# Four lanes of a transformer kernel: program order by summed round lengths instead of one round each

**Profile.** How to read it: one execution, slowest core, us unless ns; L and a number is a source line. 1 busy time by engine, 2 the same in 40 slices (tenths; PEclk the granted TensorE clock), 3 DMA queues, 4 the chain that set the end, 5 groups by cost and what they waited for, 6 DMA issues and landing times.

```text
span 3506.0 us, 58694 instructions
## 1 busy us (share of the span) xinstructions
PE 2876.1 (82%) x21827; PEld 2249.4 (64%) x21827; DVE 2199.3 (63%) x7008; ACT 1789.0 (51%) x4471; POOL 1317.6 (38%) x1400
## 2 busy tenths in 40 slices
PE   4779999999999999956878957788768778587886
PEld 2358888888888888844656545575446565365654
DVE  4346666666666666646656775567766567755676
ACT  4644544544454445434555645655546556356564
POOL 2434433433343343428261044721182520547110
PEclk9579999999999999977988868998879898798997
DMA  1000000000000000020000000000000000000000
GB/s 28 1 1 1 2 1 1 1 2 1 1 1 2 1 1 1 1 69 1 1 1 1 1 13 1 1 1 1 7 7 1 1 1 1 12 1 1 1 1 7
DMA packets 18909, 15.83 MB, mean 5 GB/s; under 512 B 2880, under 2 KB 17344, under 8 KB 18624
## 3 DMA queue, kind: packets, MB, share of 16 engines
q1 hardware_dynamic: 18624, 12.07, 1.2%
HBM read 9.97 MB, written 2.10 MB: 3 GB/s over the span
## 4 chain that ended last, share of the span: by engine, by line
PE 23%; POOL 11%; DVE 10%; ACT 9%; DMA 1%; issue 1%; SPq 0%; POOLq 0%; DVEq 0%
ACT work L910 4%; PE psum L1162 3%; POOL work L996 3%; PE psum L857 3%; POOL work L1000 3%; DVE work L784 3%; ACT work L1196 2%; PE psum L1154 2%; PE psum L1170 2%; POOL work L989 2%; POOL work L990 2%; PE psum L859 1%; PE psum L812 1%; PE psum L1043 1%; PE psum L848 1%
## 5 line engine op out<-in xcount | busy, mean ns | idle before, releaser
L626 POOL TENSOR_TENSOR a_turn<-a_turn,a_raw 128x544 f32<-128x544 f32 (+1 forms) x384 | 441.8, 1161 | 806.1 <-DVE a_raw L559 806.0
L410 PE MATMUL psum<-a_state 128*128 128x136 f32 x3072 | 414.3, 287 | 0.5 <-DVE a_state L565 0.5
L415 PE MATMUL psum<-a_raw 128*128 128x136 f32 x3072 | 406.1, 283 | 5.8 <-DVE a_raw L559 5.8
L410 PEld LDWEIGHTS psum<-a_state 128*128 128x128 f32 x3072 | 381.9, 194 | 29.8 <-issue 28.8
L415 PEld LDWEIGHTS psum<-a_raw 128*128 128x128 f32 x3072 | 374.3, 191 | 39.4 <-issue 28.2
L498 ACT ACTIVATE a_turn<-a_state 128x544 f32<-128x544 f32 (+1 forms) x320 | 182.0, 580 | 353.2 <-DVE a_state L565 351.7
L559 DVE SCALAR_TENSOR_TENSOR a_raw<-a_state,psum 128x544 f32<-128x544 f32 x384 | 275.1, 719 | 113.9 <-PE psum L410 109.8
L728 POOL TENSOR_TENSOR small<-small,minus_half 128x2 f32<-128x2 f32 x144 | 99.7, 694 | 641.7 <-DVE small L722 640.8
L565 DVE SCALAR_TENSOR_TENSOR a_state<-psum,a_turn 128x544 f32<-128x544 f32 x320 | 229.9, 722 | 115.9 <-PE psum L415 68.2
L1196 ACT ACTIVATE work<-work,small 128x128 f32<-128x128 f32 (+1 forms) x512 | 190.7, 445 | 174.4 <-DVE small L1227 174.4
L910 ACT ACTIVATE work<-work,small 128x128 f32<-128x128 f32 (+1 forms) x512 | 218.2, 510 | 106.2 <-DVE small L958 106.2
(11 more groups left out here) (244 smaller groups left out, 6712.3 us busy)
## 6 DMA issues: line engine op xcount, KB each, us to landing
stream<-in_x SPq DMA_DIRECT2D x4, 512.0 KB, 6.2
x<-in_x SPq DMA_DIRECT2D x16, 128.0 KB, 2.2
out<-x SPq DMA_DIRECT2D x16, 128.0 KB, 1.8
b_wqkv<-in_b_wqkv SPq DMA_DIRECT2D x2, 768.0 KB, 5.4
f_w<-in_f_w SPq DMA_DIRECT2D x2, 341.0 KB, 6.1
b_rope<-in_b_rope SPq DMA_DIRECT2D x2, 256.0 KB, 4.3
b_wo<-in_b_wo SPq DMA_DIRECT2D x2, 256.0 KB, 5.9
d_w<-in_d_w SPq DMA_DIRECT2D x2, 256.0 KB, 2.8
```

The lines of the kernel that those rows point to most:

```text
L410: mm = pe.matmul(out_of(j), st[:, j, 0:P], st[:, j, :], start=True, stop=True)
L415: mm = pe.matmul(out_of(j), diff[:, j, 0:P], diff[:, j, :], start=True, stop=True)
L626: pool.tensor_tensor(lin[:, :, columns], part[:, :, columns], diff[:, :, columns], ALU.subtract).then_inc(*did("pool.lin"))
```

**Timings so far.**

| what | value |
|---|---|
| median of 3 runs | 3527.67 us (3526.05 to 3539.5) |
| the profiled execution's own time | 3507.38 us |
| its span | 3506.0 us |
| mean granted clock of PE in it | 0.891 of full speed |
| busy share of the span: PE, PEld, DVE, ACT, POOL | 82%, 64%, 63%, 51%, 38% |

**Computes.**

```
x = x + ln(nystrom_attention(ln(x)))       # first part of the kernel
x = x + ln(local_ffn(ln(x)))               # second part, two layers of:
      # h = shift(x); q,k,v = h@wqkv; q,k = rope(l2norm(q)), rope(l2norm(k))
      # x += softmax(q k' in a window of 64) v @ wo       (8 heads of 64)
      # h = ln(shift(x)); a,g = h@w1+b1; x += (a*gelu(g))@w2+b2
x = x + ln(causal_attention(ln(x)))        # second part, 16 heads of 8, softmax with distance bias
x = x + ln(experts(ln(x)))                 # second part, top 2 of 8 experts of rank 64
```

**Modification.** The second part is emitted by a new function, `in_turn`. Each lane has a sum, which starts at 0, 4, 8 or 12. Again and again the lane with the smallest sum emits one round on all four engines, and the number that its PE generator yields is added to its sum. Every `yield` of the PE generators gets such a number, in the same unit throughout. No instruction and no wait within a lane is added, removed or altered; a lane's own instructions keep their order. The first part still uses `interleave`. The numbers of one sequence add up to 263.5: 66.5 for each local attention, 15.5 for each feed-forward, 61.2 for the causal attention, 13.2 for the experts and 25.1 for the norms. The diff, cut to its core:

```diff
+def in_turn(programs, starts):
+
+
+    left = [list(entry) for entry in zip(programs, starts)]
+    while left:
+        entry = min(left, key=lambda e: e[1])
+        ended = [next(p, "end") for p in entry[0]]
+        if "end" in ended:
+            assert all(e == "end" for e in ended), ended
+            left.remove(entry)
+        else:
+            entry[1] += ended[0]
...
+        def norms(*times):
+            yield from times
...
             pe_turn(lane, here)
-            yield
+            yield 1.4
...
-                yield
-                yield
-                yield
+                yield 4.4
+                yield 2.6
+                yield (2.6, 4.6)[kind]
...
                     mm.then_inc(*did(f"pe.turned{i}"))
-                yield
+                yield 1.9
...
-            yield
+            yield 2.4
...
-                yield
+                yield 4.5
                 for h in range(2):
                     pe.wait_ge(*at(f"act.exped{h}"))
                     for n in range(3):
                         mm = pe.transpose(psum[:, 2 * lane + h, n * P:(n + 1) * P], ex[:, h, n * P:(n + 1) * P], ident[:, :])
                     mm.then_inc(*did(f"pe.turned{h}"))
-                yield
+                yield 1.4
...
-                yield
+                yield 2.4
...
-            yield
+            yield 1.9
...
-            yield
+            yield 2.6
...
             pe_turn(lane, here)
-            yield
+            yield 1.3
             pe.wait_ge(*at("act.feat"))
             for i in range(TPS):
                 mm = pe.transpose(b1[:, i * P:(i + 1) * P], feats[lane][:, i * P:(i + 1) * P], ident[:, :])
             mm.then_inc(*did("pe.shifted"))
-            yield
-            yield
-            yield
+            yield 1.0
+            yield 1.9
+            yield 1.0
             pe.wait_ge(*at("dve.scaled"))
             for i in range(TPS):
                 mm = pe.transpose(b0[:, i * P:(i + 1) * P], h_tok[:, i, :], ident[:, :])
             mm.then_inc(*did("pe.normed"))
-            yield
+            yield 1.1
             for part in (1, 0):
                 pe.wait_ge(*at("act.gated" if part == 0 else "dve.normed_t"))
                 for c, (lo, n) in enumerate(CHUNKS):
                     mm = pe.matmul(two[0:n, c // 2, (c % 2) * SEQ:(c % 2) * SEQ + SEQ],
                                    f_w1[layer][:, lo + part * HID:lo + part * HID + n], normed_t, start=True, stop=True)
                 mm.then_inc(*did("pe.hidden"))
-                yield
+                yield 3.5
             pe.wait_ge(*at("dve.used"))
             for i in range(TPS):
                 for c, (lo, n) in enumerate(CHUNKS):
                     mm = pe.matmul(b1[:, i * P:(i + 1) * P], gate[0:n, c, i * P:(i + 1) * P], f_w2[layer][0:n, c, :],
                                    start=(c == 0), stop=(c == 2))
             mm.then_inc(*did("pe.forward"))
-            yield
+            yield 2.2
...
             pe.wait_ge(*at("dve.scaled"))
             pe_turn(lane, here)
-            yield
+            yield 1.0
...
-            yield
-            yield
+            yield 2.2
+            yield 2.0
...
-                    yield
+                    yield 4.3
...
-                    yield
+                    yield 1.4
...
-                yield
+                yield 1.4
...
-                yield
+                yield 1.2
...
-            yield
+            yield 1.0
             pe.wait_ge(*at("act.feat"))
             for i in range(TPS):
                 mm = pe.matmul(b0[:, EXPERTS * i:EXPERTS * (i + 1)], hT[:, i * P:(i + 1) * P], d_wg[:, :], start=True, stop=True)
             mm.then_inc(*did("pe.logits"))
-            yield
+            yield 1.0
...
             mm.then_inc(*did("pe.hid"))
-            yield
-            yield
+            yield 3.2
+            yield 3.5
             pe.wait_ge(*at("dve.weighted"))
...
             mm.then_inc(*did("pe.hid_t"))
-            yield
+            yield 1.9
...
             mm.then_inc(*did("pe.out"))
-            yield
+            yield 2.6
...
-                yield from idle(3)
+                yield from norms(2.3, 3.8, 0.9)
                 pe.wait_ge(*at("dve.scaled"))
                 for layer in range(2):
                     yield from pe_local(lane, layer, here)
                     yield from pe_forward(lane, layer, here)
                     if layer == 0:
                         pe.wait_ge(*at("dve.here"))
-                yield from idle(3)
+                yield from norms(2.3, 3.8, 0.9)
                 yield from pe_causal(lane, here)
-                yield from idle(3)
+                yield from norms(2.3, 3.8, 0.9)
                 yield from pe_experts(lane, here)
-                yield from idle(2)
+                yield from norms(2.3, 1.8)
...
-        interleave([(pe_sequences(n), dve_sequences(n), act_sequences(n), pool_sequences(n)) for n in range(min(LANES, n_seq))], 3)
+        in_turn([(pe_sequences(n), dve_sequences(n), act_sequences(n), pool_sequences(n)) for n in range(min(LANES, n_seq))], (0, 4, 8, 12))
```

**Outcome.** The kernel now needs 14.6% more time.

The changed kernel took 4044.2 us (median of 4 runs, 4035.39 to 4050.55), against 3526.86 us for the kernel before in the same session: 1.146 times as long, 95% interval 1.142 to 1.151. The profiled execution of it has a span of 4045.0 us, 539 us more than that of before (3506.0).

A forecast was written before the change was run, and what follows sets the result against it. PE was taken to bound the second part without being full. The terms 3527 - 150 - 50 + 20 were summed to 3307 us, and 38 us of gain held back made 3345 us, range 3230 to 3470.

The forecast's parts named there:

- a unit of length: Second part, all lanes: a unit is worth about 1960/1066 = 1.84 us, where every round got about 4.4 us before.
- the waits ahead of the softmax transposes: PE in both attentions: 64.5 and 58.6 us waiting for the softmaxes' exponentials, part of the 303.5 us expected to halve.
- New waits behind rounds that shrank: Second part: 1.4 units, 2.6 us, between transposes and the next product; new waits cost perhaps 20 us.
- the four groups of waits: PE idle, second part: 100.4 us for rotary work, 80.0 behind norms, 64.5 and 58.6 for exponentials; 150 of 303.5 back.
- held back: 38 us of the gain reserved for waits in the shared queues that no row showed yet, giving 3345 us.
- Lanes in step: Local attention: all four lanes did scores in the same round; with offsets of 4, two multiply while two are in softmax.
- The rotary waits: PE's 100.4 us before transposes waiting for POOL; the rotary stretch grows from 13 to 18 or 21 us, filled with matmuls.
- strongest way to a slower kernel: POOL's queue: one lane's norms and feed-forward meet another's rotary work out of step, about 3600 us; slower had chance 0.13.
- The clock: PE runs slowly behind gaps; if its clock rises by three hundredths, 1500 us of matmuls lose some 50.

**Why the prediction was wrong.**

**The main cause.** The change was forecast to bring the kernel from 3527 to 3345 us; it took 4044.2, 517 us more than before. Giving the lanes' rounds unequal lengths put PE's product of probabilities and values (the value product) close behind the transposes in PE's queue, while ACT's copy between them stood in ACT's queue behind other lanes' softmax exponentials. PE's waits ahead of the two value products went from 0.2 to 233.3 us (114.6 + 118.7), 227.7 of them for ACT's copies. Moving only the exponentials back by half a round on ACT, with all lengths and starts kept in sum, took 315 of the 517 us back (3729.43 us) and brought the local attention from about 89 to 63 us per layer and wave of four sequences, below the 65 of before. Making only the loops' rounds equal took 463 us back (3581.37 us, against 3533.34 for the kernel before). The lanes' distance belongs to the cause: with the lengths kept and the lanes started 14 units apart instead of 4, one run took 3691.7 us.

**The step that failed: what a length is.** The forecast read a unit of length as time, about 1.84 us, that a lane is given between two rounds, to be filled with other lanes' matmuls. On PE it was: the waits ahead of the softmax transposes, 64.5 and 58.6 us, went to 0.0, more than the half that was forecast. But a length only sets a place in four queues at once. The exponentials go into ACT's queue at the start of the 4.5 units behind a lane's scores, and whatever other lanes emit within them stands behind. A wait that one engine is spared becomes a wait at the head of another: ACT stood idle with an exponential that could not run yet for 723 us (429.6 + 293.2), against 281 (106.2 + 174.4). That is ACT's idle time; PE lost what stood behind.

**The term that was mis-sized.** New waits behind rounds that shrank, above all the 1.4 units between transposes and product, were put at 20 us; ahead of the value products alone they were the 233 us above. The 2.6 us allowed there covered the copy itself (0.46 us on ACT), but not the exponentials of two lanes ahead of it (2.87 us in one of the longest waits of the causal attention, where PE stood for 3.26). Copies behind shortened rounds also held up the q and k projections (72.7 us, before 0.9) and the causal scores (58.5, before 13.4). On the other side, the four groups of waits of which half was to come back, 150 of 303.5 us, still held 217.1: 86 came back, 123 ahead of the softmax transposes less 37 more ahead of the other two. The forecast's sum is also added wrongly: 3527 - 150 - 50 + 20 is 3347, not 3307, so that nothing was held back in 3345. Against a miss of 700 us that is small.

**Lanes in step.** Before, all four lanes did scores in the same round of the local attention, and the forecast took that for a loss. It kept the queues in order: four lanes' exponentials, then four copies, then four products, and no product waited. ACT in the kernel before (start, duration; L910 are the exponentials, L915 the copies):

```profile
1672.03 6.73 ACT L910 ACTIVATE work<-work,small 128x128 f32<-128x128 f32 x16 [2.41 <-DVE small L958]
1678.67 1.59 ACT L915 ACTIVATE work<-psum 128x384 f32<-128x384 f32 x4
```

Lanes out of step are not slow by themselves either: with equal lengths and the same starts the local attention took 61 us. The Trainium skill, in "Perfetto Trace Analysis", section "Optimization Strategy", says that a kernel whose most-contended engine changes may gain by interleaving its regimes. The local attention agrees with that at equal lengths (61.5 against 66.1 us) and not at the changed ones (90.2).

**The rotary waits.** Half of the 100.4 us that PE waited for POOL's rotary work was to come back; it became 126.7. Busy time by stretch (duration, PE, PEld, DVE, ACT, POOL, granted clock, DMA) in the rotary work of the second layer, first wave, the kernel before:

```profile
1734.00:1813.00 79.00, 55.85 (x281) 37.41 (x280) 46.01 (x127) 44.08 (x97) 71.23 (x77) 0.86 0.00 1
```

and the changed kernel:

```profile
1766.00:1846.00 80.00, 48.49 (x186) 29.05 (x184) 41.96 (x71) 33.83 (x76) 69.48 (x75) 0.80 0.00 0
```

POOL was busy for 71 of 79 us and 69 of 80 us: nearly full in both, so a larger gap between a lane's own rounds did not help there. The distance between lanes did: with starts 8.3 and 14 units apart PE waited 36.5 and 79.2 us for the rotary work, though with 8.3 the wait behind the norms rose to 128.9 us. The forecast's strongest way to a slower kernel lay in this queue, norms and feed-forward of one lane meeting another's rotary work, at about 3600 us; the dear one was ACT's.

**The clock.** It was to rise by three hundredths and save 50 us. In the second part, from 1500 us to the end, it fell from 0.85 to 0.73, and PE's busy time grew by 253 us. Before, changed, and with equal lengths in the loops:

```profile
1500.00:3506.00 2006.00, 1520.13 (x9977) 1106.49 (x9975) 1278.28 (x5134) 1047.41 (x2367) 734.28 (x818) 0.85 0.02 6
1500.00:4045.00 2545.00, 1772.87 (x9940) 1283.66 (x9938) 1321.68 (x5130) 1046.23 (x2365) 730.41 (x817) 0.73 0.01 5
1500.00:3575.00 2075.00, 1520.81 (x9993) 1081.88 (x9991) 1332.34 (x5136) 1037.24 (x2369) 727.85 (x818) 0.85 0.02 6
```

The matmuls of the whole execution are the same 21827 each time; the causal scores took 512 ns each in the changed kernel instead of 371. The runs speak for the clock following the waits rather than causing them: with equal lengths in the loops it was 0.85 again in the second part, and PE's busy time 2876.4 us, against 2876.1 before. The Trainium skill, in "TensorE: Matmul & The Clock Gate", section "What's actually happening", puts it that "the default state is throttled, and activity releases the throttle"; the stretches from 2000 to 2500 us agree (0.72 with 1896 matmuls started, 0.85 with 2555), though a lower clock also lets fewer start, so that the two figures alone don't show which came first.

**What stays open.** With equal lengths in the loops the kernel is still 1.5% slower than before; the whole of it is PE's idle time, 698.9 us against 629.9. By the stage times it lies where the lengths were left as changed: from the feed-forward's last product to the second layer's V (51.0 to 67.0 us per wave), all of it between the q and k projections and V, and from the experts to the next wave's V (83.2 to 92.5 us). There PE still waited 71.6 us ahead of the q and k projections, mostly for ACT's copies, where it had waited 0.9; that may be the same cause outside the loops, but it is not shown, since no run altered these lengths. Which order held the causal attention at 149 us with the late exponentials, against 117.7 before, is not known either: 62.7 us of waits for DVE's half of the copies stood there, but moving DVE's maxima back as well cut these to 24.1 us and left the stage at 149.0.

**What to carry to other kernels.**

Where several lanes share in-order queues, a round's length on one engine is not slack for the others: look at what the same round puts into each queue at its start, and ask which short instruction of another lane then stands behind a long one. A wait that disappears in front of one instruction should be looked for in front of the next one that depends on it, before it is counted as a gain. Keep producer, copy and consumer about equally far apart in the order (3581.37 us here), or emit a late instruction when its input is due rather than together with the one that starts the chain (3729.43 us). Measure the second: with the maxima moved back too, it came to 3969.88 us.

**What was not expected of the hardware.**

A copy of 0.46 us cost PE up to 3.26 us of standing, and the standing cost more in the matmuls that followed: about half of the 539 us (253) is the same matmuls running at a lower granted clock, 0.73 in the second part against 0.85. When the waits ahead of the products went away, in the run with equal loop lengths, the clock there was 0.85 and that half went with them. The mean over a whole execution shows this less well (0.891 before, 0.813 changed, 0.910 with equal lengths), since it holds the first part, which the change did not touch.
